# Spreading attention weights over 128 rows: by DMA in place of a matmul

### What is the reference?

```python
Q = jnp.einsum('bmd,hdk->bhmk', x, P_q)
K = jnp.einsum('bmd,hdk->bhmk', x, P_k)
V = jnp.einsum('bmd,hdv->bhmv', x, P_v)
logits = jnp.einsum('bhmk,bhnk->bhmn', Q, K) * math.sqrt(D_K)
...
key_weights = jax.nn.softmax(logits, axis=-1)
o = jnp.einsum('bhmm,bhmv->bhmv', key_weights, V)
y = jnp.einsum('bhmv,hdv->bmd', o, P_o)
```

### What does the change do?

The transposition now gives 16 float32 rows in place of 32 rows of high and low parts. Each pair's two rows are read by one DMA with a broadcast of 64 and written to 128 partitions of a new SBUF buffer. VectorE multiplies the values with that buffer instead of a PSUM bank. The matmul, its constant, the two VectorE instructions that made the parts, and the step's turn on a PSUM bank are gone.

```diff
-            pair_rows = sb("pair_rows", [2 * H, PAIRS, P])
-            pair_rows_r = sb("pair_rows_r", [2 * H, PAIRS, P], F32R)
-            wgt_rows = sb("wgt_rows", [2 * H, T], F32R)
+            wgt_rows = sb("wgt_rows", [H, T])
+            wgt_spread = sb("wgt_spread", [P, PAIRS, T])
...
+        spread_in = [ctx.enter_context(nc.semaphore(f"spread_in{i}")) for i in range(PAIRS)]
...
+                    for b in range(B):
+                        sp.wait_ge(s["wgt_rows_ok"], level("wgt_rows_ok", 0, b, 1))
+                        for n in range(PAIRS):
+                            if b > 0:
+                                sp.wait_ge(s["vw_ok"], level("vw_ok", 0, b - 1, n + 1))
+                            sp.dma_start(wgt_spread[:, n], wgt_rows[2 * n:2 * n + 2, :].unsqueeze(1).broadcast_to([2, DK, T])
+                                         ).then_inc(spread_in[n], 16)
...
-                    copy(wgt_rows[:], bank[0:2 * H, :]).then_inc(s["wgt_rows_ok"], 1)
+                    if not isinstance(b, int) or b > 0:
+                        for c in range(PAIRS):
+                            act.wait_ge(spread_in[c], b * 16)
+                    copy(wgt_rows[:], bank[0:H, :]).then_inc(s["wgt_rows_ok"], 1)
...
-                    dve.wait_ge(s["spread"], level("spread", 0, b, n + 1))
+                    dve.wait_ge(spread_in[n], b * 16 + 16)
...
-                    v.tensor_tensor(vw[:, n], vt[:, n], bank[:], ALU.mult).then_inc(s["vw_ok"], 1)
+                    v.tensor_tensor(vw[:, n], vt[:, n], wgt_spread[:, n], ALU.mult).then_inc(s["vw_ok"], 1)
...
-                dve.wait_ge(s["wgt_step"], level("wgt_step", 0, b, 2))
-                v.tensor_copy(wgt_parts[:, :, 0:H].bitcast(F32R), wgt[:]).then_inc(s["wgt_step"], 1)
-                dve.wait_ge(s["wgt_step"], level("wgt_step", 0, b, 3))
-                v.tensor_tensor(wgt_parts[:, :, H:2 * H].bitcast(F32R), wgt[:], wgt_parts[:, :, 0:H],
-                                ALU.subtract).then_inc(s["wgt_step"], 1)
...
-                        ins = nc.tensor.transpose(bank[0:2 * H, P * t:P * (t + 1)], wgt_parts[:, t], ident[:])
+                        ins = nc.tensor.transpose(bank[0:H, P * t:P * (t + 1)], wgt[:, t], ident[:])
                     ins.then_inc(s["wgt_turned"], 1)
-                elif step == "spread":
-
-                    pe.wait_ge(s["wgt_rows_ok"], level("wgt_rows_ok", 0, b, 1))
-                    mm(bank[:], pair_rows_r[:, n], wgt_rows[:], start=True, stop=True).then_inc(s["spread"], 1)
```

More of the change, by code:

```diff
@@ L101, in build @@
         wgt = sb("wgt", [P, NT, H])
-        wgt_parts = sb("wgt_parts", [P, NT, 2 * H])
         mu = sb("mu", [P, 2])
@@ L223, in build @@
             "w_turned": [(3, 0), (0, 0), (0, 0), (2 * NE + 1, 0)],
-            "w_hi": [(7, 0), (0, 0), (4, 0), (2 * NE + 2, 0)],
+            "w_hi": [(6, 0), (0, 0), (4, 0), (2 * NE + 2, 0)],
             "w_lo": [(3, 0), (0, 0), (6, 0), (2 * NE + 1, 0)],
@@ L243, in build @@
             "diag_ok": [(0, PAIRS), (0, 0), (0, 0), (0, 0)],
-            "wgt_step": [(0, 4), (0, 0), (0, 2 * GROUPS), (0, 0)],
+            "wgt_step": [(0, 2), (0, 0), (0, 2 * GROUPS), (0, 0)],
             "wgt_turned": [(0, 1), (0, 0), (0, GROUPS), (0, 0)],
             "wgt_rows_ok": [(0, 1), (0, 0), (0, GROUPS), (0, 0)],
-            "spread": [(0, PAIRS), (0, 0), (0, 0), (0, 0)],
             "vw_ok": [(0, PAIRS), (0, 0), (0, 0), (0, 0)],
@@ L509, in build @@
         out_dram = out.rearrange("b (t p) d -> b p t d", p=P)
-        N_FIRST, N_X, N_W0, N_TURN, N_REST = 16 * 3, 16 * (B - 1), 16 * 3, 16 * 18, 16 * 9
+        N_FIRST, N_X, N_W0, N_TURN, N_REST = 16 * 3, 16 * (B - 1), 16 * 3, 16 * 17, 16 * 9
         N_QK = 16 * (9 + 6 * GROUPS)
@@ L529, in _ @@
                     sp.dma_start(sub_f[SUB * i:SUB * (i + 1), n], a[name].rearrange("(r p) k -> p r k", p=SUB)).then_inc(turn_in, 16)
-            sp.dma_start(pair_rows[:], a["pair_rows"]).then_inc(turn_in, 16)
             sp.dma_start(po_raw[:].rearrange("p c (h v) -> p (c h) v", h=2),
@@ L762, in _ @@
             act.wait_ge(turn_in, N_TURN)
-            copy(pair_rows_r[:], pair_rows[:]).then_inc(s["w_hi"], 1)
             for n, bank in enumerate(turn_banks):
@@ L1306, in attention_step @@
                 elif step == "turn_w":
-                    pe.wait_ge(s["wgt_step"], level("wgt_step", 0, b, 4))
+                    pe.wait_ge(s["wgt_step"], level("wgt_step", 0, b, 2))
                     for t in range(NT):
-                        ins = nc.tensor.transpose(bank[0:2 * H, P * t:P * (t + 1)], wgt_parts[:, t], ident[:])
+                        ins = nc.tensor.transpose(bank[0:H, P * t:P * (t + 1)], wgt[:, t], ident[:])
                     ins.then_inc(s["wgt_turned"], 1)
-                elif step == "spread":
-                    pe.wait_ge(s["wgt_rows_ok"], level("wgt_rows_ok", 0, b, 1))
-                    mm(bank[:], pair_rows_r[:, n], wgt_rows[:], start=True, stop=True).then_inc(s["spread"], 1)
                 elif step == "turn_y":
@@ L1332, in wait_read @@
                 name, k = {"q": ("q_ok", n + 1), "k": ("k_ok", n + 1), "v": ("v_ok", n + 1),
-                           "turn_w": ("wgt_rows_ok", 1), "spread": ("vw_ok", n + 1), "turn_y": ("y_copied", 1),
+                           "turn_w": ("wgt_rows_ok", 1), "turn_y": ("y_copied", 1),
                            "turn_x": ("xt_lo_ok", 1)}[step]
@@ L1342, in attention_turn @@
                 else:
-                    last = {0: ("turn_w", -2, 0), 1: ("spread", -2, PAIRS - 1)}
+                    last = {0: ("turn_w", -2, 0), 1: ("turn_y", -3, 0)}
                     if b == B:
@@ L1368, in attention_turn @@
                             elif u == 1 and isinstance(b, int) and b == 0:
+                                pe.wait_ge(s["w_hi"], 5)
+                            elif u == 2 and isinstance(b, int) and b == 0:
                                 pe.wait_ge(s["w_hi"], 6)
-                            elif u == 2 and isinstance(b, int) and b == 0:
-                                pe.wait_ge(s["w_hi"], 7)
                             elif u < 2 and (not isinstance(b, int) or b > 0):
@@ L1382, in attention_turn @@
                         for step, off, n in steps[u]:
-                            if step in ("q", "k", "v", "turn_w", "spread", "turn_y", "turn_x"):
+                            if step in ("q", "k", "v", "turn_w", "turn_y", "turn_x"):
                                 take(proj_ps.index(step_bank(step, n)), (step, off, n))
```

### What does the profiler show before the change?

One profiled execution on the slowest core, in us unless ns is written; L12 is line 12 of the kernel. 1 busy time (PEld: TensorE's weight loads), 2 busy tenths in 40 slices (PEclk: granted clock), 3 DMA queues, 4 the chain that ended last, 5 costly groups with the idle time before them and its releaser, 6 DMA issues.

```text
span 1641.7 us, 32507 instructions
## 1 busy us (share of the span) xinstructions
PE 1459.5 (89%) x11178; PEld 871.2 (53%) x11178; DVE 1038.8 (63%) x2269; ACT 856.7 (52%) x1995; POOL 562.6 (34%) x737
## 2 busy tenths in 40 slices
PE   5889999999999868688999999998986999999997
PEld 3444444444444336355555555555545777777775
DVE  4766867668676649646556565565525677667665
ACT  4666666566666522145445454444544545555553
POOL 2655656556565514000000000000001555555555
PEclk9999999999999969559768787787877999999999
DMA  7100000000000000000000000000001000000000
GB/s 143 25 1 1 1 0 0 0 0 0 0 0 1 1 20 1 1 2 4 2 3 3 3 3 3 3 3 3 3 2 50 1 8 6 2 5 6 6 7 13
DMA packets 40258, 13.77 MB, mean 8 GB/s; under 512 B 23440, under 2 KB 39836, under 8 KB 40148
## 3 DMA queue, kind: packets, MB, share of 16 engines
q1 hardware_dynamic: 40148, 12.27, 3.3%
HBM read 9.64 MB, written 2.10 MB: 7 GB/s over the span
## 4 chain that ended last, share of the span: by engine, by line
PE 50%; issue 17%; DVE 16%; POOL 9%; ACT 4%; SPq 1%; DMA 1%; POOLq 0%; ACTq 0%; DVEq 0%
POOL act_lo L687 7%; PE proj_ps L1482 6%; PE proj_ps L1285 6%; PE unit_ps L1379 5%; PE unit_ps L1525 4%; PE proj_ps L1327 4%; PE proj_ps L1287 3%; PE proj_ps L1286 3%; PE unit_ps L1521 3%; DVE negmax L1051 2%; ACT probs L749 2%; DVE negmax L1166 2%; DVE delta L966 2%; PE score_ps L1525 2%; DVE qa L1130 1%
## 5 line engine op out<-in xcount | busy, mean ns | idle before, releaser
L629 POOL TENSOR_TENSOR on_diag<-probs,ident 128x256 f32<-128x256 f32 x256 | 186.7, 729 | 208.0 <-ACT probs L749 205.7
L749 ACT ACTIVATE probs<-unit_ps,negmax 128x128 f32<-128x128 f32 (+3 forms) x352 | 183.7, 533 | 77.0 <-DVE negmax L1051 75.9
L1166 DVE TENSOR_REDUCE negmax<-unit_ps 128x2 f32<-128x768 f32 (+3 forms) x160 | 132.3, 847 | 135.2 <-PE unit_ps L1525 135.2
L687 POOL TENSOR_TENSOR act_lo<-act_s,act_hi 128x512 fp32r<-128x512 f32 x128 | 164.1, 1289 | 144.7 <-ACT act_hi L884 144.5
L851 ACT ACTIVATE pt<-unit_ps 128x256 f32<-128x256 f32 (+1 forms) x192 | 114.4, 632 | 132.4 <-PE unit_ps L1525 129.9
L1051 DVE TENSOR_REDUCE negmax<-unit_ps 128x2 f32<-128x256 f32 (+3 forms) x176 | 141.8, 818 | 55.7 <-PE unit_ps L1379 50.5
L1379 PE MATMUL unit_ps<-k_all,q_all 64*128 64x128 f32 (+3 forms) x704 | 147.5, 497 | 0.0
L1238 DVE TENSOR_TENSOR act_f<-silu,unit_ps 128x512 f32<-128x512 f32 x144 | 97.5, 685 | 76.3 <-ACT silu L900 72.1
L1521 PE MATMUL unit_ps<-sub_bf 32*128 32x96 bf16 (+3 forms) x2816 | 114.7, 218 | 34.7 <-DVE qa L1130 26.3
L612 POOL TENSOR_TENSOR prstd<-pvar,power 128x4 f32<-128x4 f32 x32 | 32.3, 1009 | 329.3 <-DVE pvar L934 328.6
L900 ACT ACTIVATE silu<-unit_ps 128x512 f32<-128x512 f32 x144 | 85.2, 597 | 110.9 <-PE unit_ps L1287 104.4
(11 more groups left out here) (231 smaller groups left out, 3325.1 us busy)
## 6 DMA issues: line engine op xcount, KB each, us to landing
x<-in_L_attn_x SPq DMA_DIRECT2D x8, 256.0 KB, 4.6
out<-x SPq DMA_DIRECT2D x8, 256.0 KB, 2.3
qa<-negmax_rows SPq DMA_DIRECT2D x64, 8.0 KB
w_raw<-in_L_attn_P_q SPq DMA_DIRECT2D x1, 512.0 KB, 5.4
w_raw<-in_L_attn_P_k SPq DMA_DIRECT2D x1, 512.0 KB, 7.3
w_raw<-in_L_attn_P_v SPq DMA_DIRECT2D x1, 512.0 KB, 7.6
po_raw<-in_L_attn_P_o SPq DMA_DIRECT2D x1, 512.0 KB, 4.4
e_raw<-in_L_ffn_Wg SPq DMA_DIRECT2D x4, 128.0 KB, 2.3
```

The costliest lines, as they stand in the source:

```text
L629: nc.gpsimd.tensor_tensor(on_diag[:, u % 2], probs[:, u % NU, :, P * t:P * (t + 1)], ident[:].unsqueeze(1).broadcast_to([P, 2, P]), ALU.mu ...
L687: nc.gpsimd.tensor_tensor(act_lo[:, n % NA, i], (act_s if n else act_f)[:, i], act_hi[:, n % NA, i].bitcast(F32), ALU.subtract).then_inc(s ...
L749: nc.scalar.activation(probs[:, u % NU, i, 0:w], score_units[u % NU][:, i, 0:w], ACT.Exp, bias=negmax[:, t, 2 * c + i:2 * c + i + 1], accu ...
L1166: v.tensor_reduce(negmax[:, t, GH * g + 2 * pair:GH * g + 2 * pair + 2], fill_ps(2 * (SLOTS * g + u))[:, :, at:at + P * (t + 1)], AX_X, AL ...
```

### How fast was the old version?

| | |
|---|---|
| time, median of three runs | 1650.6 us (1648.81 to 1656.08) |
| the profiled execution | 1643.52 us, span 1641.7 us |
| PE busy | 1459.5 us (89%) |
| PEld busy | 871.2 us (53%) |
| DVE busy | 1038.8 us (63%) |
| ACT busy | 856.7 us (52%) |
| POOL busy | 562.6 us (34%) |
| chain that ended last | PE 50%, issue 17%, DVE 16%, POOL 9%, ACT 4%, DMA 1% |
| DMA | 13.77 MB, mean 8 GB/s |

### What was expected?

It took the spreading transfers, 78 us for eight against 52.5 us to hide in, to bound the first attention: 1650.6 + 193 (seven batches) - 7 (faster units) + 57 (last batch), about 1890 us; it predicted 1880 us, range 1670 to 1960.

### Faster or slower?

Run time went up by 18.6%.

The changed kernel takes 1958.5 us (median of four runs) against 1652.9 us, a ratio of 1.186 (95% interval 1.181 to 1.192): 306 us slower. The two profiled spans are 1951.1 and 1641.7 us, 309.4 us apart.

What follows compares the result with a forecast made beforehand.

Steps and rivals of the forecast that it cites:

- one DMA engine per source row: First attention, each pair's DMA of 256 KB out of two rows: two engines expected, from 40 earlier DMAs out of four rows.
- a pair's transfer: First attention, spreading DMA: 6.5 us with two engines side by side, 13 us taking turns; middle 9.7 us, 78 us for eight.
- The 0.10 us: Time per data packet of 2 KB: 0.3% of 16 engines over 340 us, 16.3 us, shared by 160 data packets.
- The 9.5 us a pair: Estimate for a pair's transfer from the skill's 27.6 GB/s for four neighbouring partitions on one port; no row showed the port.
- 24.5 of a batch's 32 units: First attention, rows ready near unit 1.5 to last use at unit 26: 52.5 us hides transfers; excess 27.5 us, seven batches, 193 us.
- faster units: First attention, remaining units after the spreading matmuls go: 7 us off the 193 us that seven batches lose.
- the terms of the sum: Whole kernel: 1650.6 + 193 - 7 + 57, given as about 1890 us, with 1880 us predicted.
- the last batch lose 57 us: Last batch, no units to hide behind: 78 us replaces 12.5 us, less 8 us of projection overlapped, plus 57 us.
- TensorE nearly full: Middle of first attention: removing eight spreading matmuls saves at most 8.7 us a batch; about half, 35 us over eight, expected back.
- Its rival: First attention: transfers spread over all engines and hide, 35 us come back, last batch loses 5 us: 1620 us; faster, chance 0.13.

### Why was the prediction right in direction and too low in time?

The main cause is the source of the broadcast. The two rows of a pair are spread over 128 partitions by a DMA that reads them over and over, and both lie where reads of the two ran at only 26 GB/s together, so 256 KB take 10.2 us a pair and 82 us a batch, where a whole batch took 67.8 us before. Another 20.9 us of each batch run with no transfer beside them, and so a batch takes 103.3 us. With the two rows moved 64 partitions apart, and the same bytes, packets and two engines, the rate was 49 GB/s and the kernel took 1659.3 us in place of 1958.5. With the two rows 32 partitions apart it took 1961.8 us. With only the two rows themselves moved, 4 KB a pair and the other 126 rows left at zero, the loss was gone: 1632.4 us.

Point by point:

- The prediction had one DMA engine per source row, so two engines. That was right: the trace has two of sixteen engines busy (12.4%). It wasn't the limit: with each row sent by sixteen engines, fourteen of them busy on average, the rate stayed mostly at 24 to 30 GB/s, with short peaks, and the kernel took 1848.9 us. The Trainium skill (DMA: Bandwidth & Descriptors, "Why a DMA increments its semaphore by 16 and not by 1", on how many engines) takes the largest count up to 16 that divides, on both sides, the slowest dimension longer than 1; the traces agree, with two engines for a leading 2, and fourteen of sixteen busy for a leading 64.
- It had a pair's transfer between 6.5 us (both engines side by side at 0.10 us a packet) and 13 us (taking turns), and took 9.7 us. The measured 10.2 us is near, but that was luck, as the middle of two bounds was no reason. The 0.10 us came from small DMAs of the second attention in which each engine had one packet of 2 KB; here it was 0.156 us with the rows side by side and 0.086 us with them 64 partitions apart. So the two engines do wait for each other, on a path that is faster than the upper bound supposed. The Trainium skill (SBUF — State Buffer, the DMA port swizzle), which the prediction named, puts partitions 0 to 3, and those 32 further, on one port, those 64 further on another, and gives 27.6 GB/s for partitions 0 to 3. These runs agree on where the paths part, with 26 GB/s for neighbours, 26 for 32 apart and 49 for 64 apart. The 9.5 us a pair estimated from that figure is no nearer to 10.2 than the 9.7 was.
- It let the transfers hide behind 24.5 of a batch's 32 units, 52.5 us, so that a batch grows by 27.5 us, less 1 for faster units. This is the step that failed most. A batch grew by 35.5 us (103.3 against 67.8). Of the 9 us that were missing, 2 are the transfers (81.9 us in place of 80), 1 is the length of a batch before, taken as 68.6 us, and 6 are the stretch behind the last product. The prediction gave that stretch the other 7.5 units, all equal, at a slightly faster pace: 15 us. It took 20.9 us. Units aren't equal: in that stretch stands the output projection, 7.06 us, which is counted as no unit. The trace of before had it to be read: from the last product of a batch at 345.26 us to the next rows at 365.28 it took 20.0 us. Seven times 9 us is some 63 of the 78 us by which 1880 us fell short. Another 14 us are no mechanism: the terms of the sum add up to 1893.6 us, and the forecast stood below that without a reason.
- It had the last batch lose 57 us, because nothing hides its transfers. That was near: it lost 59.5 us.
- It had TensorE nearly full, so that 35 us would come back if the DMA were free. That was too much. With only 4 KB moved for a pair the kernel took 1632.4 us, 1% less than before, and a batch in the middle gained 1.1 us in place of 4.4. TensorE's busy share was read as its limit, but a unit also waits for the exponentials that free its score bank, and from 100 to 560 us TensorE's weight loads waited 52.4 us for them in place of 26.2. The estimate also counted 21.0 us of idle time ahead of the spreading step's weight loads, from 200 to 500 us; weight loads overlap the matmuls, and ahead of that step's matmuls TensorE stood idle for only 4.0 us there.
- Its rival was that the transfers go over all engines and hide entirely, 1620 us. Sixteen engines gave 1848.9 us. What the rival overlooked is the read side, which more engines don't widen.

Two small terms stay open. Everything behind the first attention took 5.1 us more, and 4.2 us more (1053.6 us against 1049.4) in the run that moved only two rows, so it isn't the transfers; TensorE's mean granted clock in that part was 0.83 and 0.84 of full speed against 0.85 before, and whether that is the cause no run shows. And the stretch behind the last product of a batch is 0.9 us longer than before, with a granted clock of 0.86 (379.0 to 399.9 us of the changed kernel) in place of 1.00 (345.3 to 365.3 us before); how much of this is the clock is not shown.

### What carries over to other kernels?

A broadcast by DMA reads its few source rows once for every copy. Price its bytes at the rate at which the partitions that hold the source can be read (26 GB/s for the two rows here), however many partitions they are written to, and compare that, per repetition, with the time in which it has to hide; then add one full transfer where the last repetition has nothing beside it. Read that time to hide from the trace, from the last use to the next source rows, and not from a mean per unit. If the source rows can be put 64 partitions apart, the price here was half. And a matmul that is taken off a busy TensorE may give little back: here its time went in part into the next wait, the one for the exponentials.

### What did the runs show of the hardware?

- Where the source rows lay set the rate of these DMA reads of SBUF: two rows side by side 26 GB/s, 32 partitions apart 26 GB/s, 64 apart 49 GB/s, each with two engines.
- More engines on one source helped little: 0.156 us a 2 KB packet with two engines, 0.93 us with fourteen busy, at nearly the same total rate outside the peaks, and 8.6 us a pair in place of 10.2. A rate of 50 to 66 GB/s showed about where the reads moved to the next four partitions.
- The busy share of the DMA engines didn't show what bound them: two engines were as full at 26 GB/s (12.4%) as at 49 GB/s (13.0%).
